# Expert rows laid side by side in DRAM and read on two queues; layer-norm statistics taken where the rows are last written

### What is the reference?

```python
def _layernorm(x, axis=-1, eps=1e-05):
    m = jnp.mean(x, axis=axis, keepdims=True)
    v = jnp.var(x, axis=axis, keepdims=True)
    return (x - m) / jnp.sqrt(v + eps)

# x: (3125, 256) float32
xn = _layernorm(x)                                            # norm 0
x = x + L0_gnn(xn, edge_index, ...) + L0_mix(xn, ...)         # attention; its projection is added last
x = x + L0_ffn(_layernorm(x), ...)                            # norm 1
xn = _layernorm(x)                                            # norm 2
x = x + L1_gnn(xn, edge_index, ...) + L1_mix(xn, ...)
x = x + L1_ffn(_layernorm(x), ...)                            # norm 3

# inside L0_ffn: gates from a graph attention over 65536 edges, then
topk_s, topk_i = jax.lax.top_k(scores, 2)
w = jax.nn.softmax(topk_s, axis=-1)
for ei in range(4):
    g = jnp.where(topk_i == ei, w, 0.0).sum(-1)
    hh = gelu(x @ W1[ei] + b1[ei])
    out = out + g[..., None] * (hh @ W2[ei] + b2[ei])
```

### What was edited?

`expert_rows` in DRAM has the four experts' rows of a node side by side, 4 KB, where it had four planes. The buffer for reading them back holds all 25 tiles instead of five. ScalarE issues the reads of the first 15 tiles at the start of the gates' block, ahead of its square root there; SyncE issues the other 10 in the block that mixes. The weighted adds go through a group of five tiles for one expert after the other, with one wait after each five. The `bn_stats` of norms 1, 2 and 3 leave the norm's block: they are issued after each group's last write to `xres`, in the projection of the first attention, in the mixing block and in the projection of the second attention. Norm 0 keeps its own.

```diff
@@ -105,7 +105,7 @@
         edge_sums = dram("edge_sums", (LISTROWS, SLOTS * ACCS))
         gates_dram = dram("gates_dram", (N, EXPERTS0))
         xn_spill = dram("xn_spill", (128, 2, N))
-        expert_rows = dram("expert_rows", (EXPERTS0, N, C))
+        expert_rows = dram("expert_rows", (N, EXPERTS0, C))
 
         xres = keep("xres", [P, T, C])
         ident = keep("ident", [128, 128])
@@ -115,6 +115,7 @@
         start2 = keep("start2", [128, 1])
         blocks2 = keep("blocks2", [128, 1])
         ends2 = keep("ends2", [128, OWN])
+        norm_stats = keep("norm_stats", [P, T, 6])
         block_pairs = keep("block_pairs", [1, 2], I32)
 
         tri = keep("tri", [128, 128])
@@ -1028,13 +1029,13 @@
                 act.wait_ge(self.folded, 3)
                 nc.scalar.activation(self.b[:], ps[0:1, 7, :], ACT.Copy).then_inc(self.folded_out, 1)
 
-        def layer_norm(tag, xnT, parts=None, spill=False, pool_program=None, fold=None):
+        def layer_norm(tag, xnT, parts=None, spill=False, pool_program=None, fold=None, first=False):
 
             with ExitStack() as phase, nc.Block() as block:
                 def s(name, shape, dt=F32):
                     return phase.enter_context(nc.sbuf_tensor(f"{tag}_{name}", shape, dt))
 
-                stats = s("stats", [P, T, 6])
+                stats = norm_stats
                 neg_mean = s("neg_mean", [P, T])
                 diff = s("diff", [P, T])
                 var = s("var", [P, T])
@@ -1056,9 +1057,10 @@
                 @block.vector
                 def _(dve):
                     step = Steps(dve, dve_step)
-                    with step.loop(T, 1) as t:
-                        step(nc.vector.bn_stats(stats[:, ds(t, 1), :].rearrange("p t n -> p (t n)"),
-                                                xres[:, ds(t, 1), :].rearrange("p t c -> p (t c)")), by_itself=True)
+                    if first:
+                        with step.loop(T, 1) as t:
+                            step(nc.vector.bn_stats(stats[:, ds(t, 1), :].rearrange("p t n -> p (t n)"),
+                                                    xres[:, ds(t, 1), :].rearrange("p t c -> p (t c)")), by_itself=True)
 
                     step(nc.vector.tensor_tensor(neg_mean[:], stats[:, :, 1], stats[:, :, 4], ALU.add))
                     step(nc.vector.tensor_tensor(diff[:], stats[:, :, 1], stats[:, :, 4], ALU.subtract))
@@ -1305,7 +1307,7 @@
                     parts = Parts("agg0", first, C + 1)
                     with ExitStack() as norm:
                         layer_norm("ln0", norm.enter_context(nc.sbuf_tensor("xnT0", [128, 2, N], F32)), parts=parts,
-                                   spill=True, fold=folded)
+                                   spill=True, fold=folded, first=True)
                     aggregate_and_transpose("agg0a", parts, aggT, sT)
                 parts = Parts("gcn", conv)
 
@@ -1630,6 +1632,11 @@
                                 dve.wait_ge(rows_done, t + 1)
                                 x_t = xres[:, ds(t, 1), :].rearrange("p t c -> p (t c)")
                                 nc.vector.tensor_tensor(x_t, ps[0:P, ROW_BANK[j], 0:C], x_t, ALU.add).then_inc(rows_out, 1)
+                            alone(dve, rows_out, g * TG + 2 * TG)
+                            for j in range(TG):
+                                t = g * TG + j
+                                nc.vector.bn_stats(norm_stats[:, ds(t, 1), :].rearrange("p t n -> p (t n)"),
+                                                   xres[:, ds(t, 1), :].rearrange("p t c -> p (t c)"))
 
         end_part()
 
@@ -2063,7 +2070,7 @@
                                 for j in range(TG):
                                     t = g * TG + j
                                     alone(sp, rows_out, t + (e * T + TG + 1))
-                                    sp.dma_start(expert_rows[e, ds(t * P, P), :], rows_y[:, j, :]
+                                    sp.dma_start(expert_rows[ds(t * P, P), e, :], rows_y[:, j, :]
                                                  ).then_inc(rows_stored[j], 16)
 
                         def spread_keys(b):
@@ -2226,6 +2233,9 @@
                         expert(3, 0, 3)
                         weigh(earlier * 2 + 1)
                         expert(3, 3, G)
+
+                rows_in = routed.enter_context(nc.sbuf_tensor("rows_in", [P, T, EXPERTS0, C], F32))
+                rows_landed = [sem(f"mixed_landed{g}") for g in range(G)]
 
                 with ExitStack() as own, nc.Block() as gates_block:
                     def q(name, shape, dt=F32):
@@ -2270,6 +2280,9 @@
 
                     @gates_block.scalar
                     def _(act):
+                        for t in range(3 * TG):
+                            act.dma_start(rows_in[:, t, :, :], expert_rows[t * P:(t + 1) * P, :, :]
+                                          ).then_inc(rows_landed[t // TG], 16)
                         act.wait_ge(var_ready, 1)
                         nc.scalar.activation(gstd[:], gvar[:], ACT.Sqrt).then_inc(std_ready, 1)
                         act.wait_ge(marks_ready, 1)
@@ -2327,40 +2340,31 @@
                         dve.sem_inc(gates_ready, 1)
 
 
-            with ExitStack() as phase, nc.Block() as block:
-                rows_in = phase.enter_context(nc.sbuf_tensor("rows_in", [P, TG, EXPERTS0, C], F32))
-                landed = [sem(f"mixed_landed{j}") for j in range(TG)]
-                mixed = sem("mixed")
-                mix_step = sem("mixed_step")
-
-                @block.sync
-                def _(sp):
-                    with sp.Fori(0, G) as g:
-                        for j in range(TG):
-                            t = g * TG + j
-                            alone(sp, mixed, t + 1)
-                            sp.dma_start(rows_in[:, j, :, :],
-                                         expert_rows[:, ds(t * P, P), :].rearrange("e p c -> p e c")
-                                         ).then_inc(landed[j], 16)
-                    for j in range(TG):
-                        sp.wait_ge(landed[j], 16 * G)
-
-                @block.vector
-                def _(dve):
-                    step = Steps(dve, mix_step)
-                    dve.sem_inc(mixed, TG)
-                    with step.loop(G, TG * (EXPERTS0 - 1)) as g:
-                        for j in range(TG):
-                            t = g * TG + j
-                            dve.wait_ge(landed[j], g * 16 + 16)
-                            x_t = xres[:, ds(t, 1), :].rearrange("p t c -> p (t c)")
+                with nc.Block() as block:
+                    mix_step = sem("mixed_step")
+
+                    @block.sync
+                    def _(sp):
+                        for t in range(3 * TG, T):
+                            sp.dma_start(rows_in[:, t, :, :], expert_rows[t * P:(t + 1) * P, :, :]
+                                         ).then_inc(rows_landed[t // TG], 16)
+                        for g in range(G):
+                            sp.wait_ge(rows_landed[g], 16 * TG)
+
+                    @block.vector
+                    def _(dve):
+                        step = Steps(dve, mix_step)
+                        for g in range(G):
+                            dve.wait_ge(rows_landed[g], 16 * TG)
                             for e in range(EXPERTS0):
-                                ins = nc.vector.scalar_tensor_tensor(
-                                    x_t, rows_in[:, j, e, :], gates[:, ds(t, 1), e], x_t, ALU.mult, ALU.add)
-                                if e == EXPERTS0 - 1:
-                                    ins.then_inc(mixed, 1)
-                                else:
-                                    step(ins)
+                                for j in range(TG):
+                                    t = g * TG + j
+                                    ins = nc.vector.scalar_tensor_tensor(
+                                        xres[:, t, :], rows_in[:, t, e, :], gates[:, t, e:e + 1], xres[:, t, :],
+                                        ALU.mult, ALU.add)
+                                step(ins)
+                            for j in range(TG):
+                                nc.vector.bn_stats(norm_stats[:, g * TG + j, :], xres[:, g * TG + j, :])
 
         end_part()
 
```

### Where does the old version spend its time?

One profiled execution on the slowest core, in us unless ns is written; L12 is line 12 of the kernel. 1 busy time (PEld: TensorE's weight loads), 2 busy tenths in 40 slices (PEclk: granted clock), 3 DMA queues, 4 the chain that ended last, 5 costly groups with the idle time before them and its releaser, 6 DMA issues. The chain is left out here.

```text
span 5710.3 us, 89773 instructions
## 1 busy us (share of the span) xinstructions
PE 4089.8 (72%) x24382; PEld 2938.0 (51%) x24433; DVE 2544.1 (45%) x7046; ACT 1000.1 (18%) x1937; POOL 579.0 (10%) x667
## 2 busy tenths in 40 slices
PE   4888756995699886543536394069797889949997
PEld 1333344663685883322424263059693349926775
DVE  6999878997202112521323022430304656533333
ACT  0233412221001012010102031000000114413332
POOL 1000001000000000045443501000002110000000
PEclk9999956777898999666768697579898989969998
DMA  2111202220340430010101111234240000010000
GB/s 88 45 69 72 92 15 66 81 81 30 137 157 4 187 122 3 0 46 7 39 6 39 18 43 42 80 131 168 105 179 28 0 0 0 3 15 15 11 11 22
DMA packets 143410, 322.78 MB, mean 57 GB/s; under 512 B 47703, under 2 KB 97615, under 8 KB 128821
## 3 DMA queue, kind: packets, MB, share of 16 engines
q1 hardware_dynamic: 129047, 307.88, 15.5%
q0 software_dynamic: 14000, 10.47, 1.3%
q10 hardware_dynamic: 274, 3.33, 0.1%
HBM read 246.14 MB, written 76.96 MB: 57 GB/s over the span
## 5 line engine op out<-in xcount | busy, mean ns | idle before, releaser
L499 DVE TENSOR_SCALAR hot_key<-col_iota,edge_key,neg_group 128x625 bf16<-128x625 int16 x1104 | 486.6, 441 | 0.0
L532 PE MATMUL ps<-hot_key,hot_src 128*126 128x512 bf16 (+1 forms) x2208 | 450.9, 317 | 45.0 <-DVE hot_key L499 21.4
L2000 POOL DMA_INDIRECT fetched<-node_table,src_idx x384 | 384.8, 1002 | 123.9 <-issue 123.9
L2142 PE MATMUL ps<-table_thirds,src_hot 125*128 125x168 bf16 x1536 | 147.8, 247 | 293.5 <-issue 289.9
L532 PEld LDWEIGHTS ps<-hot_key,hot_src 128*126 128x126 bf16 x2208 | 211.4, 135 | 275.3 <-DVE hot_key L499 238.7
L1096 PE MATMUL ps<-ident,ln_xs 125*128 125x125 f32 x200 | 49.4, 378 | 378.2 <-DVE ln_xs L1078 378.0
L497 DVE TENSOR_SCALAR hot_src<-col_iota,src_low 128x125 bf16<-128x125 int16 x1104 | 281.4, 255 | 39.2 <-PE ps L532 34.7
L2142 PEld LDWEIGHTS ps<-table_thirds,src_hot 125*128 125x128 bf16 x1536 | 120.6, 101 | 321.2 <-issue 321.0
L2109 PE MATMUL ps<-xnT,ew 128*128 (+2 forms) x640 | 192.1, 456 | 123.9 <-issue 45.5
L1096 PEld LDWEIGHTS ps<-ident,ln_xs 125*128 125x128 f32 x200 | 28.4, 188 | 400.1 <-issue 396.8
L755 PE MATMUL ps<-row_hot,slot_hot 128*128 128x512 f16 x1088 | 229.4, 362 | 3.5 <-DVE row_hot L914 1.9
(11 more groups left out here) (516 smaller groups left out, 7035.1 us busy)
## 6 DMA issues: line engine op xcount, KB each, us to landing
adjacency<-counts SPq DMA_DIRECT2D x125, 312.5 KB, 2.2
agg0a_adj<-adjacency SPq DMA_DIRECT2D x25, 1562.5 KB, 6.4
agg1a_adj<-adjacency SPq DMA_DIRECT2D x25, 1562.5 KB
agg1b_adj<-adjacency SPq DMA_DIRECT2D x25, 1562.5 KB, 6.7
agg0b_adj<-adjacency SPq DMA_DIRECT2D x15, 1562.5 KB, 6.6
own_in<-own_rows SPq DMA_DIRECT2D x34, 512.0 KB, 3.9
spare<-adjacency SPq DMA_DIRECT2D x10, 1562.5 KB, 6.5
expert_rows<-rows_y SPq DMA_DIRECT2D x100, 125.0 KB
```

What stands on the lines that cost most here:

```text
L499: nc.vector.tensor_scalar(hot_key[:, j, :], col_iota[:], edge_key[:, ds(chunk, 1)], neg_group[:, ds(group, 1)], ALU.subtract, ALU.is_equal ...
L532: last = nc.tensor.matmul(sums[:, b:e], hot_src[:, j, :], hot_key[:, j, b:e], start=False, stop=True, skip_group_check=True)
L2000: pool.indirect_dma_start(out=fetched[:, q, j, :], out_offset=None, in_=node_table, in_offset=bass.IndirectOffsetOnAxis(ap=src_idx[:, q, j ...
L2142: last = nc.tensor.matmul(pick_bank(i, k, many)[:, slot * MIDS * GAT:(slot + 1) * MIDS * GAT], src_hot[i][0:P, tier, edges_of], table_thir ...
```

### How fast was the old version?

| | before |
|---|---|
| median of 3 runs | 5706.81 us (5706.38 to 5713.01) |
| profiled execution, own time | 5712.33 us |
| its span | 5710.3 us |
| busy: PE / DVE / ACT / POOL | 72% / 45% / 18% / 10% of the span |
| mean granted clock of TensorE | 0.842 |

### What did the forecast say?

The prediction took the reads to bound the reading back and VectorE to work alone in the norms, with TensorE setting nothing; 63 (statistics) + 44 (reading back) = 107 us off 5706.8 gave 5600 us, range 5582 to 5625.

### What happened to the run time?

New time over old: 0.9824, so faster.

| | before | after |
|---|---|---|
| median, 10 runs each | 5708.34 us (5689.23 to 5749.22) | 5604.31 us (5601.66 to 5658.37) |
| ratio, after to before | | 0.9824, 95% interval 0.9796 to 0.9851 |
| profiled execution, own time | 5712.33 us | 5607.74 us |
| its span | 5710.3 us | 5606.0 us |
| busy: PE / DVE / ACT / POOL | 72 / 45 / 18 / 10% | 73 / 45 / 18 / 10% |

The kernel is 104 us faster, where 107 were forecast, and the ratio, which is estimated from all runs and is not the quotient of the two medians, lies clear of 1. Five points of the program split the span. Each is the start of an instruction in the timeline; "root" is the norm's square root on ScalarE.

What follows compares the result with a forecast made beforehand.

Steps and rivals of the forecast that it cites:

- Statistics, forecast at 63 us net: Norms 1 to 3: moving their statistics out saves 77 us, part of which comes back in the projections; net 63 us.
- 11 us coming back: First projection: VectorE is busy 77 of 107 us, so 25 statistics added there cost some 11 us.
- 2 to 3 us were expected: Second projection: VectorE has slack, busy 18 of 57 us, so only the last group's statistics show, 2 to 3 us.
- Reading back, forecast at 44 us with the statistics in it: Gates and mixing: the stage, from 3550.1 to near 3665.5 us before, ends near 3621, so 44 us won.
- I put both at 10 us: Gates' block: ScalarE's 15 issues before its square root, plus the gates' DRAM round trip meeting the bulk, cost 10 us together.
- a full queue issues at the pace of the data: ScalarE's 15 reads: smaller transfers should issue quicker, but once the queue is full, issue goes at the data's pace.
- none or 25 us: Main doubt, gates' block: how long ScalarE's queue holds the square root; none or 25 us moves the sum either way.
- rival of a slower kernel: Issue blocks ScalarE until most of 7.7 MB moved, gates' pieces wait, over 120 us in all: 5725 us; chance slower 0.02.
- forecast to be 61 us: Mixing: data mostly ahead, VectorE bounds with 100 adds and 25 statistics, 48.4 + 10.7 us and short waits, 61 us.

### Why the prediction held, and where it was off

**The main cause of the measured time.** The change wins 104 us: about 70 by taking three norms' statistics out of blocks in which VectorE worked alone, nearly 23 by reading the experts' rows differently, most of it by asking for them earlier, and some 12 in stretches that it does not touch. With the statistics moved alone, the three stretches that end in these norms' square roots were 69 us shorter (19.6, 21.1 and 28.4, the last with 4 us in it of a projection that ran faster, which is not the change); with the reads changed alone, the stretch from the gates' block to the third norm fell from 172.7 to 150.4 us.

**Statistics, forecast at 63 us net: right in mechanism, a little low.** Each norm loses about 26 us, 25 times 0.427 us and 0.61 us of waiting. For the first projection, the block that ends the first attention, the forecast had 11 us coming back because VectorE is busy there, and 5.5 did: its rows took 91.4 us instead of 87.9, 3.5 us longer, and behind them come a wait of 0.24 us and the last five statistics, 1.73 us. Five without a wait between them cost 0.35 us each, not 0.43, and a good 4 us of the 25 fell into VectorE's waits for TensorE. In the second projection 2 to 3 us were expected, and the last group's 1.7 us and a wait of 0.24 show. There the rows also ran 4 us faster, 44.9 us instead of 48.9. That is not the change: they took 44.6 us in a kernel with only the reads changed and 44.8 us in the kernel before with only the rows of its reads cut.

**Reading back, forecast at 44 us with the statistics in it: 22.8 measured** (172.7 - 123.9 - 26.0 for the third norm's statistics, which the forecast had in its other term). The step that failed is the term "I put both at 10 us", for ScalarE's issue of the reads, which holds its square root, and the gates' round trip through DRAM beside the bulk. The issue of 15 transfers took 44.8 us, the square root came 31.35 us after VectorE began to wait for it, the loads of the gates' weights landed some 5 us later than before, and the round trip took 11.7 us instead of 7.9. The gates' block grew by 40 us, from 28.7 to 69. The prediction had seen this danger and named its rule, that a full queue issues at the pace of the data, but did not work it out: 7.7 MB at the 118 GB/s of the old reads are 65 us. For the late square root it allowed "none or 25 us", and it came 31 us late. Its rival of a slower kernel, in which the issue blocks ScalarE until most of the bytes have moved and the gates' pieces wait too, came about in kind: it put over 120 us on this, and no row gave that price.

Some 9 us of it came back in the mixing. It was forecast to be 61 us, and it took 52. Adds issued five at a time without waits take 0.42 us each, where they took 0.484, and the statistics in it cost nothing (52.2 us with them, 52.3 without), because VectorE would have waited for the last rows anyway.

**What set that pace.** While transfers of 125 rows were read, the share of busy DMA engines was 0.32 with pieces of 4 KB, on SyncE's queue and on ScalarE's, and 0.34 with the pieces of 1 KB of before; 5 of 16 engines are 0.31. When each tile was read as 112 and 13 rows, the share rose to 0.96 and the pace from 131 to 262 GB/s, and the kernel took 5568.2 us instead of 5604.3. In the kernel before, the same cut alone doubled the pace to 228 GB/s and shortened the stretch by 50.7 us. With the cut in both kernels, all else that the change does to the reads is worth 5 us, not 22.8. The Trainium skill, page "DMA: Bandwidth & Descriptors", section "Why a DMA increments its semaphore by 16 and not by 1", says that a transfer uses the largest number of engines up to 16 that divides the slowest dimension on both of its sides. Worked out from that, an estimate is 5 engines for 125 rows, 16 for 112 and 13 for 13. The shares of the row reads agree with it; the traces do not name the engines.

The share tripled and the pace only doubled. A piece of 4 KB took 159 ns (median of the packets in the trace) with 125 rows and 234 ns with the rows cut, so each engine was slower when all were at work. No run here shows why.

The Trainium skill, page "DMA: Bandwidth & Descriptors", section "Issuing engines are not separate DMA queues", says that transfers issued by different engines run on the same 16 DMA engines, and that issuing from several saves only the time that it takes to initiate them. The traces agree as far as they go: the pace was 131 GB/s on ScalarE's queue and on SyncE's, and a small read on SyncE's queue took 34.2 us beside the bulk on ScalarE's. No run had two queues reading in bulk at once.

**The late square root is a symptom.** With five reads ahead of it and ten behind the exponential, it ran 31 us sooner, and nothing was won (5603.0 us): the gates' read of 3125 pieces of 16 bytes then took 34.2 us beside the bulk, and the mixing began 70 us behind the block's start as against 69. With the rows cut and the root still behind all 15 reads, it began at 38 us. So with reads issued ahead, what bounds its start is how long the 7.7 MB take, whichever small step stands behind them.

**The total was closer than its terms.** The forecast was 107 us, 63 and 44. Measured are about 70 and 22.8. Most of the rest is TensorE's clock in parts that no line of the change touches: from the third norm's root to the second attention's first projected row the profiled runs show 1293.2 us before and 1277.8 after, and the projection behind it was 4 us quicker; against that, the stretch with the experts was 6.3 us longer. Within the first of these the granted clock stood at 0.50 for 243 us before and for 214 after; half of that difference is 15 us. Five profiled runs, one of them of the kernel before with only the rows cut, show 1277.8 to 1281.2 us in that stretch, two show 1334.4 and 1335.3 with the granted clock at 0.50 for 100 us of uninterrupted matmuls. The 15 us are thus not tied to the change's code. Whether shorter stretches ahead of it make the early rise of the clock more frequent is open; nine of ten runs of the changed kernel lie at 5602 to 5613 us, so it is at least frequent there. The 6.3 us are not the change's either: four more kernels with the same code in the stretch with the experts took 1123.8 to 1125.5 us for it, less than the 1127.1 of before and the 1133.4 of the changed kernel's profiled run. What lengthened that run is open. It had 13 us more at the lower clock there than before, which would fit, but another kernel had 8 more and took 1125.3 us.

Luck thus had a part: some 13 us from stretches that the change does not touch, most of it the clock, and 7 more from the statistics covered the 21 that the reads lacked. The change itself is worth about 90 us. The whole times say the same, if runs with the lower clock are set beside each other: eight of 19 runs of before, at a mean granted clock of 0.836 to 0.840 where the others have 0.842 to 0.844, have a median of 5746.8 us, and the one of the changed kernel at 0.842, where the others have 0.849 to 0.852, took 5658.4 us, 88 less.

### What carries over to other kernels?

Read the DMA share of a stretch that waits for data before changing layouts or queues: here a share of 0.32 with a full queue meant that most engines had nothing to do, and the number of rows in the transfer was the reason (125 rows 0.32, cut into 112 and 13 rows 0.96). Bulk reads put ahead of an engine's small work held that work for 31 us, and put behind it they held the small transfers for 34; estimate that delay as bytes over the measured rate before choosing the place. Short reductions over data just written cost between nothing and 5.5 us for 25 in a stage that waits for another engine or for data, and 1 us each in a block of their own in which each is waited for. And sum a stretch's parts before trusting a total: a forecast can be met by terms that miss in opposite directions.

### What was not expected of the hardware?

- Transfers of 125 rows used 0.32 to 0.34 of the DMA engines' time at 118 to 131 GB/s, cut ones 0.96 to 0.97 at 228 to 262 GB/s.
- With three times the share the pace only doubled: the median packet of 4 KB took 159 ns with 125 rows and 234 ns with the rows cut, and one of 1 KB 46 ns and 69 ns.
- Twice as many transfers were issued in a third of the time: 30 in 14.9 us, where 15 larger ones on fewer engines took 44.8. There the issue waited for the data: with five of the 15 issued by themselves, these took 6.3 us, and the other ten 24.5.
- A transfer of 49 KB in pieces of 16 bytes, 4.9 us in the changed kernel with the queues nearly empty, took 34.2 us beside ten bulk reads on another queue.
- Adds of 125 by 256 in a row without waits take 0.42 us each, and 0.484 with waits between them; `bn_stats` 0.35 and 0.427.
- TensorE's granted clock stayed at 0.50 for 100 us of back-to-back matmuls (250 in 50 us instead of 476) in two of eight profiled runs, at the same place of the program.
